# A routed feed-forward kernel: its units in five lists instead of two, and its results fetched back while the last units run

## Chip, cores and metric

The kernel runs on one core of one Trainium2 chip. The metric is the device time of one execution in microseconds (us). Three runs of the kernel before gave 451.24, 451.63 and 452.98 us, median 451.63 us. The profiled execution is another one and took 446.93 us.

## What is computed

Cut to what matters (B = 8, S = 1024, D = 128, E = 8 experts, H = 512; 8 x 1024 = 8192 tokens):

```python
x = x + gnn(layernorm(x), adj, ...)          # touches only the first 25 of each 1024 tokens
xt = layernorm(x).reshape(8192, 128)
probs = softmax(xt @ Wr + br)                 # router: 8 experts
top_p, top_idx = top_k(probs, 2)              # two experts for each token
weights = top_p / top_p.sum(-1)
xe = layernorm(xt) * ln_g[e] + ln_b[e]
h = gelu(xe @ W1[e] + b1[e])                  # 128 -> 512
y = h @ W2[e] + b2[e]                         # 512 -> 128
out = (weights[:, :, None] * y[chosen]).sum(1)
return x + out.reshape(8, 1024, 128)
```

The kernel computes y only for the two chosen experts: 16384 rows of 128 numbers.

## The kernel before

**Three stages.** (1) The tokens are taken in NS = 8 groups of 1024 (128 partitions x B = 8 tiles). For each group the router picks two experts, VectorE works out a place for each of the 2048 copies in a DRAM table `pool` that has a region per expert, and GpSimd sends the rows there with indirect DMAs (`send`, L510). The small graph network runs in between and changes group 7 (`LAST`) alone. (2) The rows of `pool` are worked off in NU = 71 units of 256 consecutive rows, each of one expert. (3) Each token's two results, weighted by its gates, are added to its row of `res`, which goes to the output.

**The table of units.** Which 256 rows a unit takes, and so which expert, is a table in `unit_t` that VectorE works out once the last group has its places (L1034 to L1059: a chain of small operations, each of which waits for the one ahead of it through the helper `after`). Before the change the units stand in two lists of eight experts each (V = 16): EARLY = 49 whole units that the first HEAD = 7 groups have filled, and then the rest. SyncE starts the first 48 of them once the rows of seven groups are sent (`head_sent`) and the others once all rows are (`all_sent`).

**One unit.** SyncE loads 256 rows (`load`, L440) and, three units later, their token numbers `kept` (`load_ids`, L453). TensorE transposes the rows (L1307), multiplies them up (L1325) and, two units later, down (L1343, L1348). ScalarE applies gelu (L685) and makes the first half of its fp16 part (L693). VectorE copies the transposed rows (L1075), makes the second half and the rest (L1084, L1093) and adds the bias to the result (L1112, L1119). GpSimd scatters the 256 result rows to the DRAM tensor `picked` at their token numbers, with two indirect DMAs for a unit (`store`, L567). Buffers go round in UNROLL = 6 slots: `load` of unit u waits until unit u-6 is transposed, and `load_ids` of unit u until the stores of unit u-6 have landed. SyncE's program is one queue in order, so that a wait in it holds all that stands behind it.

**The end.** After its last `load_ids` SyncE waits until every store has landed (`all_stored`, L367) and then fetches `picked` back in 16 halves of 512 KB (L466), a group of tokens being two halves. Four groups fit in `yb`, which lies in the tile `shared` over the buffers of the units. ScalarE multiplies the second result of each token by its gate (L708, four instructions for each half), VectorE multiplies the first one and adds it to `res` (L1156, four for each half), waits for ScalarE and adds the other (L1161, one for each half). SyncE then writes the half to the output (L475) and issues the next fetch behind that. ScalarE and VectorE stand in order too: their part of the end follows their last unit.

Of the kernel before, what the change touches and what calls it, by code (L numbers as in the profile page):

```python
# [19 lines left out]
ALU = mybir.AluOpType  # L20
# [4 lines left out]
I32 = mybir.dt.int32  # L25
# [3 lines left out]
P = 128  # L29
# [10 lines left out]
HALVES = 2  # L40
UNIT = HALVES * P
UNROLL = 6
IDS_LAG = 3
HEAD = 7
# [19 lines left out]
def build(nc, x, adj, gW1, gb1, gW2, gb2, fusion, Wr, br, ln_g, ln_b, W1, b1, W2, b2,  # L64
          both_in, member_in, out):
    B, S, D = x.shape
# [11 lines left out]
    assert PASSES >= 3 and REST >= 3  # L78
    CAP = N + UNIT

    EARLY = (2 * HEAD * (S // (S // P)) * B - E * (UNIT - 1) + UNIT - 1) // UNIT
    EARLY_PASSES = EARLY // UNROLL
    assert 2 < EARLY_PASSES < PASSES
    V = 2 * E

# [5 lines left out]

    NS = S // P
    LAST = NS - 1

    def tile_of(g):
        return (g + 1) % NS

# [6 lines left out]
    with ExitStack() as ctx:  # L104
        def sb(name, shape, dt=F32):
            return ctx.enter_context(nc.sbuf_tensor(name, shape, dt))

        def sem(name):
            return ctx.enter_context(nc.semaphore(name))
# [60 lines left out]
        ct_i = sb("ct_i", [1, E], I32)  # L170
        runs_i = sb("runs_i", [P, 2, E], I32)
        runs = sb("runs", [P, 2, E])
        upto = sb("upto", [P, 1 + V])
        before = sb("before", [P, V])
        origin = sb("origin", [P, V + 1])
# [141 lines left out]
        stored = [sem(f"stored{k}") for k in range(NB)]  # L317
        y_in = [sem(f"y_in{k}") for k in range(YB)]
        scaled = sem("scaled")
# [43 lines left out]
        def at_end(k, lag, by=1, less=0):  # L363

            return by * (PASSES + 1 + (k - lag) // UNROLL) - less

        def all_stored(eng):  # L367
            for k in range(UNROLL):
                eng.wait_ge(stored[k], 16 * HALVES * (PASSES + (k < REST)))

        @block.sync
        def _(sp):
# [83 lines left out]

            unit_loop(sp, load, mid=EARLY_PASSES, between=all_sent)
            for lag in range(IDS_LAG, 0, -1):
                load_ids(NU - lag, REST, lag, at_end)


            all_stored(sp)
            half = [slice(h * B // 2, (h + 1) * B // 2) for h in range(2)]

            def fetch(g, h):
                sp.dma_start(yb[:, g % YB, half[h], :], picked_tiles[tile_of(g)][:, half[h], :]  # L466
                             ).then_inc(y_in[g % YB] if h else x_in[g], 16)
# [115 lines left out]
        def _(act):  # L583
# [115 lines left out]
            for g in range(NS):  # L699
                for h in range(2):  # L700
                    if h:
                        act.wait_ge(y_in[g % YB], 16 * (g // YB + 1))
                    else:
                        act.wait_ge(x_in[g], 32)
                    for b in range(h * B // 2, (h + 1) * B // 2):
                        n = g * B + b
                        y = yb[:, g % YB, b, D:2 * D]
                        ins = act.activation(y, y, ACT.Copy, scale=gate[:, 1, n:n + 1])  # L708
                    ins.then_inc(scaled, 1)

        @block.vector
        def _(ve):
# [45 lines left out]
            ve.memset(upto[:, 0:1], 0.0)  # L758
            ve.memset(before[:, 0:E], 0.0)
# [4 lines left out]
            ve.memset(e_step[:, E - 1:E], -float(E - 1))  # L764
            ve.memset(e_step[:, V - 1:V], 0.0)
# [269 lines left out]
            ve.tensor_copy(ct_i[0:1, :], base[0:1, NS, :])  # L1035
            after(ve.tensor_tensor(runs_i[:, :, :], base[:, HEAD:NS + 1:NS - HEAD, :], less[:, :, :], ALU.subtract))
            after(ve.tensor_scalar(runs_i[:, :, :], runs_i[:, :, :], UNIT.bit_length() - 1, None, ALU.logical_shift_right))
            after(ve.tensor_copy(runs[:, :, :], runs_i[:, :, :]))
            after(ve.tensor_tensor_scan(upto[:, 1:1 + E], ones[:, 0:E], runs[:, 0, :], 0.0, ALU.mult, ALU.add))
            after(ve.tensor_scalar(upto[:, 1:1 + E], upto[:, 1:1 + E], float(EARLY), None, ALU.min))  # L1040
            after(ve.tensor_tensor(before[:, E:V], upto[:, 1:1 + E], upto[:, 0:E], ALU.subtract))
            after(ve.tensor_tensor(runs[:, 1, :], runs[:, 1, :], before[:, E:V], ALU.subtract))
            after(ve.tensor_tensor_scan(upto[:, 1 + E:1 + V], ones[:, 0:E], runs[:, 1, :], float(EARLY), ALU.mult, ALU.add))
            after(ve.tensor_tensor(shift[:, :], before[:, :], upto[:, 0:V], ALU.subtract))
            for i in range(2):
                ins = ve.scalar_tensor_tensor(origin[:, i * E:(i + 1) * E], shift[:, i * E:(i + 1) * E], float(UNIT),
                                              e_start[:, :], ALU.mult, ALU.add)
            after(ins)
            after(ve.tensor_tensor(shift[:, :], origin[:, 1:V + 1], origin[:, 0:V], ALU.subtract))
# [98 lines left out]
            for g in range(NS):  # L1148
                for h in range(2):
                    if h:  # L1150
                        ve.wait_ge(y_in[g % YB], 16 * (g // YB + 1))
                    else:
                        ve.wait_ge(x_in[g], 32)
                    for b in range(h * B // 2, (h + 1) * B // 2):
                        n = g * B + b
                        ins = ve.scalar_tensor_tensor(res[:, g, b, :], yb[:, g % YB, b, 0:D],  # L1156
                                                      gate[:, 0, n:n + 1], res[:, g, b, :], ALU.mult, ALU.add)
# [3 lines left out]
                    ve.tensor_tensor(to, to, yb[:, g % YB, h * B // 2:(h + 1) * B // 2, D:2 * D], ALU.add).then_inc(summed, 1)  # L1161

# [238 lines left out]
```

## Time and profile before

| | us |
|---|---|
| median of three runs (451.24 to 452.98) | 451.63 |
| the profiled execution | 446.93 |
| its span, first to last instruction | 445.2 |
| in it, VectorE busy | 346.6 |
| in it, TensorE matmuls busy | 307.4 |

The span is 1.7 us less than the profiled execution's own time, and that execution is 4.7 us below the median. In the profile a row of the timeline has its start in us from the span's start, then its length in us, the engine, the source line, what it writes and reads, and how often it stands there in a row; what follows in brackets is idle time of the engine just ahead of it. DVE is VectorE, ACT is ScalarE, POOL is GpSimd, PE is TensorE and SPq is the queue of transfers that SyncE issues. Times in SPq rows are those of the issuing, not of the transfer.

### The profile page before, as it was taken

How to read it: one execution, taken by the hardware profiler on the slowest of the kernel's cores; microseconds unless marked ns; L12 is line 12 of the kernel's file. 1: busy time of each engine (PE TensorE's matmuls, PEld its weight loads, DVE VectorE, ACT ScalarE, POOL GpSimd, SP SyncE). 2: the span in 40 equal slices, each digit the busy share in tenths (PEclk: the TensorE clock that was granted, in tenths of full speed). 3: DMA queues.
4: the chain of work that ended last, by engine and by line, in shares of the span. 5: the costliest groups of instructions: out<-in, count | busy, mean ns of one | idle time of the engine just before them, and what ended most of it. 6: DMA issues, size and time to landing. Idle time of an engine off the chain costs nothing.

```text
span 445.2 us, 10973 instructions
## 1 busy us (share of the span) xinstructions
PE 307.4 (69%) x2726; PEld 267.0 (60%) x2727; DVE 346.6 (78%) x889; ACT 298.0 (67%) x607; POOL 290.5 (65%) x302
## 2 busy tenths in 40 slices
PE   0465066996779041399799999999999999960000
PEld 0443054894666031178689999999999999950000
DVE  6666956724178599369799999999999999980995
ACT  2475295537900472188699999999999999950853
POOL 2025777777777778757777787777777777773000
PEclk9999999957585555599999999999999999995555
DMA  6898111111111211445443333333333333213999
GB/s 184 221 333 239 48 56 48 56 53 48 55 52 49 63 43 48 150 102 124 113 96 93 95 97 96 104 92 91 84 96 94 79 89 75 61 44 100 353 369 312
DMA packets 73554, 51.24 MB, mean 115 GB/s; under 512 B 26829, under 2 KB 68125, under 8 KB 73526
## 3 DMA queue, kind: packets, MB, share of 16 engines
q1 hardware_dynamic: 64886, 34.06, 29.2%
q0 software_dynamic: 8640, 16.87, 11.7%
q8 instruction: 10, 0.16, 0.1%
q14 instruction: 18, 0.15, 0.1%
HBM read 28.56 MB, written 23.14 MB: 116 GB/s over the span
## 4 chain that ended last, share of the span: by engine, by line
PE 56%; DVE 21%; SPq 7%; issue 5%; DMA 5%; ACT 4%; POOL 1%; POOLq 0%; DVEq 0%; ACTq 0%
PE bank L1325 18%; PE bank L1343 12%; PE bank L1348 6%; PE bank L1220 4%; PE bank L1307 3%; PE bank L1229 3%; DVE res L1156 3%; DVE stats L859 3%; PE bank L1248 2%; DMA shared<-picked 2%; DVE res L1161 2%; PE bank L1198 2%; PE bank L1187 2%; PE bank L1206 1%; PE bank L1207 1%
## 5 line engine op out<-in xcount | busy, mean ns | idle before, releaser
L567 POOL DMA_INDIRECT picked<-shared,kept x142 | 157.1, 1107 | 43.6 <-issue 43.3
L517 POOL DMA_INDIRECT pool<-rows,pos x128 | 129.1, 1009 | 64.2 <-issue 37.2
L685 ACT ACTIVATE shared<-bank,b1T,scl 128x256 f32<-128x256 f32 x284 | 136.9, 562 | 18.0 <-PE bank L1325 12.0
L1343 PE MATMUL bank<-w2p,shared 128*128 x568 | 105.3, 273 | 2.3 <-DVE shared L1093 2.3
L1325 PE MATMUL bank<-shared,w1p 128*128 128x256 f16 x852 | 106.4, 275 | 0.5 <-ACT shared L685 0.4
L1093 DVE SCALAR_TENSOR_TENSOR shared<-shared,scl 128x1024 f16<-128x1024 f32 x71 | 90.7, 1278 | 0.4 <-ACT shared L693 0.3
L1348 PE MATMUL bank<-w2p,shared 128*128 x568 | 89.8, 219 | 0.0
L1325 PEld LDWEIGHTS bank<-shared,w1p 128*128 x852 | 80.3, 98 | 10.6 <-issue 1.8
L1220 PE MATMUL bank<-ident,xt 128*128 128x128 f32 x64 | 22.8, 460 | 58.1 <-ACT xt L609 58.0
L1343 PEld LDWEIGHTS bank<-w2p,shared 128*128 128x128 f16 x568 | 55.5, 98 | 8.5 <-issue 2.9
L1348 PEld LDWEIGHTS bank<-w2p,shared 128*128 128x128 f16 x568 | 55.5, 98 | 1.7
L693 ACT ACTIVATE shared<-shared,scl 128x512 f16<-128x512 f32 x71 | 51.3, 722 | 6.7
L1220 PEld LDWEIGHTS bank<-ident,xt 128*128 128x128 f32 x64 | 12.0, 193 | 67.6 <-issue 60.5
L1112 DVE SCALAR_TENSOR_TENSOR shared<-bank,scl,xtT 128x256 f32<-128x256 f32 x71 | 34.3, 483 | 5.3 <-PE bank L1343 2.3
L708 ACT ACTIVATE shared<-shared,gate 128x128 f32<-128x128 f32 x64 | 20.4, 390 | 23.7 <-DMA shared<-picked 23.7
L1084 DVE TENSOR_SCALAR shared<-shared,scl 128x512 f16<-128x512 f32 x71 | 34.5, 486 | 1.8 <-ACT shared L685 1.8
L1307 PE MATMUL bank<-ident,shared 128*128 128x128 f16 x284 | 28.1, 223 | 8.5 <-DMA shared<-pool 8.5
L1119 DVE SCALAR_TENSOR_TENSOR shared<-bank,scl,shared 128x256 f32<-128x256 f32 x71 | 33.9, 477 | 0.1
L1075 DVE COPY shared<-bank 128x512 f16<-128x512 f16 x70 | 29.0, 415 | 5.0 <-PE bank L1307 5.0
L913 DVE TENSOR_TENSOR base<-bank,base 128x8 f32<-128x8 f32 x8 | 1.3, 166 | 38.6 <-PE bank L1240 38.6
L1229 PE MATMUL bank<-wr_sb,xtT 128*128 128x8 f32 x128 | 29.6, 362 | 2.2 <-ACT xtT L618 2.0
L1229 PEld LDWEIGHTS bank<-wr_sb,xtT 128*128 128x128 f32 x128 | 28.4, 328 | 3.4 <-ACT xtT L618 2.3
(195 smaller groups left out, 376.0 us busy)
## 6 DMA issues: line engine op xcount, KB each, us to landing
shared<-pool SPq DMA_DIRECT2D x71, 129.0 KB
shared<-picked SPq DMA_DIRECT2D x16, 512.0 KB, 6.7
res<-in_x_dram SPq DMA_DIRECT2D x8, 512.0 KB, 6.3
out_dram<-res SPq DMA_DIRECT2D x16, 256.0 KB, 6.0
picked<-shared,kept POOLq DMA_INDIRECT x142
w1f<-in_L_ffn_W_dram SPq DMA_DIRECT2D x1, 2048.0 KB, 10.8
w2f<-in_L_ffn_W_dram SPq DMA_DIRECT2D x4, 512.0 KB, 10.2
pool<-rows,pos POOLq DMA_INDIRECT x128, 2.3
```

Of the source, the lines that this page charges most:

```text
L517: po.indirect_dma_start(pool, bass.IndirectOffsetOnAxis(ap=pos[:, g, b, which:which + 1], axis=0), rows[:, g, b, :], None).then_inc(landed ...
L567: po.indirect_dma_start(picked, bass.IndirectOffsetOnAxis(ap=kept[:, n, a:a + 1], axis=0), ob[:, n, a, :], None, bounds_check=2 * N - 1, o ...
L685: ins = act.activation(hf[:, k % 2, c * UNIT:(c + 1) * UNIT], bank[2 * (k % 2) + c // 2][:, (c % 2) * UNIT:(c % 2 + 1) * UNIT], ACT.Gelu, ...
L693: act.activation(hp[:, k % 3, 0, 0:HSPLIT], hf[:, k % 2, 0:HSPLIT], ACT.Copy, scale=scl[:, 1:2]).then_inc(hi_done[k], 1)
L1084: ve.tensor_scalar(hp[:, n % 3, 0, HSPLIT:], hf[:, n % 2, HSPLIT:], scl[:, 1:2], None, ALU.mult).then_inc(halfway[n], 1)
L1093: ve.scalar_tensor_tensor(hp[:, n % 3, 1, :], hf[:, n % 2, :], scl[:, 1:2], hp[:, n % 3, 0, :], ALU.mult, ALU.subtract).then_inc(split_don ...
L1220: mm = pe.transpose(bank[4 + h][:, (b % 4) * P:(b % 4 + 1) * P], xt[:, g % 2, b, :], ident[:, :])
L1229: mm = pe.matmul(bank[6][:, b * E:(b + 1) * E], xtT[:, b * P:(b + 1) * P], wr_sb[:, :], start=True, stop=True)
L1307: mm = pe.transpose(bank[6 + n % 2][:, o:o + P // 2].bitcast(F16), blk[:, n, w:w + D // 2].bitcast(F16), ident16[:, :])
L1325: mm = pe.matmul(o, w1p[:, bass.ds(w + (2 * c + wa) * P, P)], bT[:, k % 2, xa * UNIT:(xa + 1) * UNIT], start=(m == 0), stop=(m == 2))
L1343: return pe.matmul(o[:, a * UNIT:(a + 1) * UNIT], hp[:, n % 3, 0, s], w2p[:, bass.ds(w + 2 * c * P, 2 * P)], start=(c == 0 and a == 0), st ...
L1348: return pe.matmul(o[:, a * UNIT:a * UNIT + P], hp[:, n % 3, 1, s], w2p[:, bass.ds(w + 2 * c * P, P)], start=False, stop=False)
```

## The change

The units stand in five lists of eight experts (V = 40): whole units that hold rows of the first six groups, the other whole units of the first seven groups (both together again EARLY = 49), what is left that holds rows of the first six groups, what is left that holds rows of the first seven, and the rest. So the results of groups 0 to 5 are complete when the first MOST = EARLY + E = 57 units are stored, and those of group 6 when ALL_BUT_ONE = 63 are. The number of units stays 71. The fetched results no longer go over the units' buffers: all eight groups have a place of their own, in `w1f` and `w2f` (the fp32 weights, which no one reads in the units) and in `rows` (whose rows are all sent by then). SyncE fetches groups 0 to 6 between and behind its last three `load_ids`, and only group 7 after the last store; the fetches between the output writes are gone.

```diff
-    V = 2 * E
+    LISTS = 5
+    V = LISTS * E
+    MOST = EARLY + E
+    ALL_BUT_ONE = (2 * LAST * (S // (S // P)) * B + E * (UNIT - 1)) // UNIT
...
-        YB = 4
-        take = carver(SHARED)
-        yb = take(YB * B * 2 * D).rearrange("p (k b w) -> p k b w", k=YB, b=B)
+        free = [w1f[:, :], w2f[:, :], rows[:, :, :, :].rearrange("p n b w -> p (n b w)")]
+        Y = B * 2 * D
+        yb = [free[min(g // 2, 2)][:, (g % 2 + 2 * (g // 6)) * Y:(g % 2 + 2 * (g // 6) + 1) * Y].rearrange("p (b w) -> p b w", b=B)
+              for g in range(NS)]
...
+            def fetch(g):
+                for h in range(2):
+                    sp.dma_start(yb[g][:, half[h], :], picked_tiles[tile_of(g)][:, half[h], :]
+                                 ).then_inc(last_in if h and g == LAST else x_in[g], 16)
+            def stored_below(n):
+                for k in range(UNROLL):
+                    sp.wait_ge(stored[k], 16 * HALVES * len(range(k, n, UNROLL)))
+            stored_below(MOST)
+            fetch(0)
+            fetch(1)
             for lag in range(IDS_LAG, 0, -1):
                 load_ids(NU - lag, REST, lag, at_end)
-            all_stored(sp)
...
-            for g in range(YB):
-                for h in range(2):
-                    fetch(g, h)
+                fetch(2 + IDS_LAG - lag)
+            fetch(2 + IDS_LAG)
+            stored_below(ALL_BUT_ONE)
+            fetch(LAST - 1)
+            stored_below(NU)
+            fetch(LAST)
             for g in range(NS):
                 for h in range(2):
                     sp.wait_ge(summed, 2 * g + h + 1)
                     sp.dma_start(out_tiles[tile_of(g)][:, half[h], :], res[:, g, half[h], :]).then_inc(out_sent, 16)
-                    if g + YB < NS:
-                        fetch(g + YB, h)
```

ScalarE and VectorE now wait for a whole group where they waited for a half, except in group 7. Their instructions at the end are the same ones in number, shape and order.

On SyncE's queue, behind its last `load`, stood this (names: `kept` holds the token numbers of a unit, `stored0` to `stored5` are the six slots' counts of landed stores, `summed` counts VectorE's finished halves):

```order
L453 ISA [waits stored3]
L453 DMA kept<-pool 128x2x1
L448 TENSOR_LOAD unit_t
L448 ISA x2
L453 ISA [waits stored4]
L453 DMA kept<-pool 128x2x1
L466 DMA shared<-picked 128x4x256 [waits stored3,stored4,stored2,stored5,stored1,stored0]
L466 DMA shared<-picked 128x4x256 x7
L475 DMA out_dram<-res 128x4x128 [waits summed]
L466 DMA shared<-picked 128x4x256
```

The last two rows are the start of eight pairs of an output and a fetch. Now the same queue, from the token numbers of unit 67 on, stands so:

```order
L456 ISA [waits stored1]
L456 DMA kept<-pool 128x2x1
L466 DMA w1f<-picked 128x4x256 [waits stored3,stored4,stored2,stored5,stored1,stored0]
L466 DMA w1f<-picked 128x4x256 x3
L451 TENSOR_LOAD unit_t
L451 ISA x2
L456 ISA [waits stored2]
L456 DMA kept<-pool 128x2x1
L466 DMA w2f<-picked 128x4x256 x2
```

And it ends so, from the token numbers of unit 70 on:

```order
L456 ISA [waits stored4]
L456 DMA kept<-pool 128x2x1
L466 DMA rows<-picked 128x4x256 x4
L466 DMA rows<-picked 128x4x256 [waits stored3,stored4,stored2,stored5,stored1,stored0]
L466 DMA rows<-picked 128x4x256
L466 DMA rows<-picked 128x4x256 [waits stored3,stored4,stored2,stored5,stored1,stored0]
L466 DMA rows<-picked 128x4x256
L487 DMA out_dram<-res 128x4x128 [waits summed] x16
```

Fourteen of the sixteen fetches moved ahead of the wait for the last store, eight of them ahead of the token numbers of unit 70 (groups 0 to 3), and no fetch is left among the outputs.

On VectorE the chain that makes the table of units stood so, from the counts of units per expert (`runs`) to their first rows (`origin`):

```order
L1038 CAST runs<-runs_i 128x16
L1039 SCALAR_TENSOR_TENSOR upto<-ones,runs 128x8
L1040 TENSOR_SCALAR upto<-upto 128x8
L1041 TENSOR_TENSOR before<-upto 128x8
L1042 TENSOR_TENSOR runs<-runs,before 128x8
L1043 SCALAR_TENSOR_TENSOR upto<-ones,runs 128x8
L1044 TENSOR_TENSOR shift<-before,upto 128x16
L1046 SCALAR_TENSOR_TENSOR origin<-shift,e_start 128x8 x2
```

Now, from the copy behind the same cast to the running sum over all five lists:

```order
L1053 COPY done_by<-runs 128x8
L1054 TENSOR_TENSOR counts<-runs 128x8
L1055 SCALAR_TENSOR_TENSOR firsts<-ones,counts 128x8
L1056 TENSOR_SCALAR firsts<-firsts 128x8
L1057 TENSOR_TENSOR done_by<-firsts 128x8
L1058 TENSOR_TENSOR counts<-runs,done_by 128x8
L1059 SCALAR_TENSOR_TENSOR counts<-ones,counts 128x8
L1060 TENSOR_SCALAR firsts<-counts,firsts 128x8
L1061 TENSOR_TENSOR counts<-firsts 128x8
L1062 TENSOR_TENSOR done_by<-done_by,counts 128x8
L1063 TENSOR_TENSOR done_by<-runs,done_by 128x16
L1066 SCALAR_TENSOR_TENSOR upto<-ones,counts 128x40
```

(L1065, a subtraction 128x40, stands ahead of the last row.) Behind it `shift`, `origin`, `shift` and `per_v` follow as before, 40 wide instead of 16, `origin` in one instruction instead of two.

## Rows read from the trace of the kernel before

**Rows 1.** The page: busy time of engines (share, instructions), and the span's slices.

```profile
PE 307.4 (69%) x2726; PEld 267.0 (60%) x2727; DVE 346.6 (78%) x889; ACT 298.0 (67%) x607; POOL 290.5 (65%) x302
PE   0465066996779041399799999999999999960000
GB/s 184 221 333 239 48 56 48 56 53 48 55 52 49 63 43 48 150 102 124 113 96 93 95 97 96 104 92 91 84 96 94 79 89 75 61 44 100 353 369 312
```

**Rows 2.** The chain that ended last, in order of time, from 404 us on.

```profile
404.95 2.09 DMA picked<-shared,kept
407.18 3.65 DMA shared<-picked
410.86 1.28 ACT shared L708 x4
...
432.50 6.23 DMA shared<-picked
...
440.14 0.69 DVE res L1161
```

**Rows 3.** Waits from 407 us on: who, for what, total us, times, longest.

```profile
DVE res L1156 <- DMA shared<-picked: 10.7, 1, 10.7
```

**Rows 4.** Timeline of VectorE and ScalarE: last unit instructions, then the end's halves.

```profile
395.21 0.72 ACT L693 ACTIVATE shared<-shared,scl 128x512 f16<-128x512 f32 x1
399.68 0.48 DVE L1119 SCALAR_TENSOR_TENSOR shared<-bank,scl,shared 128x256 f32<-128x256 f32 x1
412.85 1.13 DVE L1156 SCALAR_TENSOR_TENSOR res<-shared,gate,res 128x128 f32<-128x128 f32 x4
414.01 0.69 DVE L1161 TENSOR_TENSOR res<-res,shared 128x512 f32<-128x512 f32 x1
430.60 1.13 DVE L1156 SCALAR_TENSOR_TENSOR res<-shared,gate,res 128x128 f32<-128x128 f32 x4
```

**Rows 5.** Groups of instructions by line from 407 us on.

```profile
L708 ACT ACTIVATE shared<-shared,gate 128x128 f32<-128x128 f32 x64 | 20.4, 390 | 23.7 <-DMA shared<-picked 23.7
```

**Rows 6.** Timeline of VectorE and SyncE's queue while the table is made.

```profile
176.51 0.17 DVE L1038 CAST runs<-runs_i 128x16 f32<-128x16 int32 x1
176.72 0.17 DVE L1039 TENSOR_TENSOR_SCAN upto<-ones,runs 128x8 f32<-128x8 f32 x1
181.55 0.36 SPq L414 DMA_DIRECT2D xtT<-in_L_ffn_b_dram  x1
183.04 4.14 SPq L440 DMA_DIRECT2D shared<-pool  x4
```

**Rows 7.** Busy time by stretch: PE, PEld, DVE, ACT, POOL, then clock, DMA share, GB/s.

```profile
186.00:380.00 194.00, 189.60 (x2084) 171.31 (x2085) 181.80 (x323) 172.70 (x327) 148.95 (x136) 0.99 0.40 97
421.00:433.00 12.00, 0.00 (x0) 0.00 (x0) 11.70 (x34) 7.16 (x23) 0.00 (x0) 0.50 1.11 370
```

**Rows 8.** Timeline of SyncE's queue: last load, last token numbers, first eight fetches.

```profile
381.40 0.34 SPq L440 DMA_DIRECT2D shared<-pool  x1
382.88 8.94 SPq L453 DMA_DIRECT2D kept<-pool  x4
407.18 6.85 SPq L466 DMA_DIRECT2D shared<-picked  x8
```

**Rows 9.** Timeline of ScalarE: first and eighth half fetched.

```profile
410.86 1.28 ACT L708 ACTIVATE shared<-shared,gate 128x128 f32<-128x128 f32 x4 [14.92 <-DMA shared<-picked]
421.44 1.28 ACT L708 ACTIVATE shared<-shared,gate 128x128 f32<-128x128 f32 x4 [0.15 <-DMA shared<-picked]
```

**Rows 10.** Timeline of GpSimd's stores, one with VectorE's L1093 beside it.

```profile
344.48 0.98 POOL L567 DMA_INDIRECT picked<-shared,kept  x1 [0.30 <-issue]
344.90 1.28 DVE L1093 SCALAR_TENSOR_TENSOR shared<-shared,scl 128x1024 f16<-128x1024 f32 x1
398.51 0.98 POOL L567 DMA_INDIRECT picked<-shared,kept  x1 [0.30 <-DVE shared L1119]
403.66 0.98 POOL L567 DMA_INDIRECT picked<-shared,kept  x1 [0.30 <-issue]
```

More of the change, by code:

```diff
@@ L79, in build @@
     CAP = N + UNIT
+    NS = S // P
+    LAST = NS - 1
     EARLY = (2 * HEAD * (S // (S // P)) * B - E * (UNIT - 1) + UNIT - 1) // UNIT
@@ L83, in build @@
     assert 2 < EARLY_PASSES < PASSES
-    V = 2 * E
+    LISTS = 5
+    V = LISTS * E
+    MOST = EARLY + E
+    ALL_BUT_ONE = (2 * LAST * (S // (S // P)) * B + E * (UNIT - 1)) // UNIT
+    assert HEAD == LAST and MOST < ALL_BUT_ONE < NU
     HSPLIT = HC * UNIT // 2
@@ L89, in build @@
     K = NG * HALF
-    NS = S // P
-    LAST = NS - 1
     def tile_of(g):
@@ L170, in build @@
         ct_i = sb("ct_i", [1, E], I32)
-        runs_i = sb("runs_i", [P, 2, E], I32)
-        runs = sb("runs", [P, 2, E])
+        runs_i = sb("runs_i", [P, 4, E], I32)
+        runs = sb("runs", [P, 4, E])
+        firsts = sb("firsts", [P, 1 + 2 * E])
+        done_by = sb("done_by", [P, LISTS + 1, E])
+        counts = sb("counts", [P, V])
         upto = sb("upto", [P, 1 + V])
-        before = sb("before", [P, V])
         origin = sb("origin", [P, V + 1])
@@ L317, in build @@
         stored = [sem(f"stored{k}") for k in range(NB)]
-        y_in = [sem(f"y_in{k}") for k in range(YB)]
+        last_in = sem("last_in")
         scaled = sem("scaled")
@@ L457, in _ @@
             unit_loop(sp, load, mid=EARLY_PASSES, between=all_sent)
+            half = [slice(h * B // 2, (h + 1) * B // 2) for h in range(2)]
+            def fetch(g):
[8 more added lines that the diff above has]
+            fetch(1)
             for lag in range(IDS_LAG, 0, -1):
                 load_ids(NU - lag, REST, lag, at_end)
-            all_stored(sp)
[L463 to L467, printed above, removed]
-            for g in range(YB):
-                for h in range(2):
-                    fetch(g, h)
+                fetch(2 + IDS_LAG - lag)
[4 more added lines that the diff above has]
+            fetch(LAST)
             for g in range(NS):
@@ L758, in _ @@
             ve.memset(upto[:, 0:1], 0.0)
-            ve.memset(before[:, 0:E], 0.0)
+            ve.memset(firsts[:, 0:1], 0.0)
+            ve.memset(done_by[:, 0, :], 0.0)
             ve.memset(origin[:, V:V + 1], float(2 ** 20))
@@ L763, in _ @@
             ve.tensor_scalar(less[:, 1, :], e_start[:, :], -float(UNIT - 1), None, ALU.add)
-            ve.memset(e_step[:, E - 1:E], -float(E - 1))
+            ve.memset(e_step[:, :].rearrange("p (l e) -> p l e", e=E)[:, 0:LISTS - 1, E - 1:E], -float(E - 1))
             ve.memset(e_step[:, V - 1:V], 0.0)
@@ L1035, in _ @@
             ve.tensor_copy(ct_i[0:1, :], base[0:1, NS, :])
-            after(ve.tensor_tensor(runs_i[:, :, :], base[:, HEAD:NS + 1:NS - HEAD, :], less[:, :, :], ALU.subtract))
+            ve.tensor_tensor(runs_i[:, 0, :], base[:, HEAD, :], less[:, 0, :], ALU.subtract)
+            after(ve.tensor_tensor(runs_i[:, 1:4, :], base[:, HEAD - 1:NS + 1, :], less[:, 1:2, :].to_broadcast([P, 3, E]), ALU.subtract))
             after(ve.tensor_scalar(runs_i[:, :, :], runs_i[:, :, :], UNIT.bit_length() - 1, None, ALU.logical_shift_right))
@@ L1038, in _ @@
             after(ve.tensor_copy(runs[:, :, :], runs_i[:, :, :]))
[L1039 to L1048, printed above, removed]
+            ve.tensor_copy(done_by[:, 5, :], runs[:, 3, :])
+            after(ve.tensor_tensor(counts[:, 0:E], runs[:, 0, :], runs[:, 1, :], ALU.min))
@@ new lines, in _ @@
+            after(ve.tensor_tensor_scan(firsts[:, 1:1 + E], ones[:, 0:E], counts[:, 0:E], 0.0, ALU.mult, ALU.add))
+            after(ve.tensor_scalar(firsts[:, 1:1 + E], firsts[:, 1:1 + E], float(EARLY), None, ALU.min))
+            after(ve.tensor_tensor(done_by[:, 1, :], firsts[:, 1:1 + E], firsts[:, 0:E], ALU.subtract))
+            after(ve.tensor_tensor(counts[:, 0:E], runs[:, 0, :], done_by[:, 1, :], ALU.subtract))
+            after(ve.tensor_tensor_scan(counts[:, E:2 * E], ones[:, 0:E], counts[:, 0:E], 0.0, ALU.mult, ALU.add))
@@ new lines, in _ @@
+            after(ve.tensor_scalar(firsts[:, 1 + E:1 + 2 * E], counts[:, E:2 * E], firsts[:, E:E + 1], float(EARLY), ALU.add, ALU.min))
+            after(ve.tensor_tensor(counts[:, 0:E], firsts[:, 1 + E:1 + 2 * E], firsts[:, E:2 * E], ALU.subtract))
+            after(ve.tensor_tensor(done_by[:, 2, :], done_by[:, 1, :], counts[:, 0:E], ALU.add))
+            after(ve.tensor_tensor(done_by[:, 3:5, :], runs[:, 1:3, :], done_by[:, 2:3, :].to_broadcast([P, 2, E]), ALU.max))
+            flat = done_by[:, :, :].rearrange("p l e -> p (l e)")
@@ new lines, in _ @@
+            after(ve.tensor_tensor(counts[:, :], flat[:, E:V + E], flat[:, 0:V], ALU.subtract))
+            after(ve.tensor_tensor_scan(upto[:, 1:1 + V], ones[:, 0:V], counts[:, :], 0.0, ALU.mult, ALU.add))
+            after(ve.tensor_tensor(shift[:, :], flat[:, 0:V], upto[:, 0:V], ALU.subtract))
+            after(ve.scalar_tensor_tensor(origin[:, 0:V].rearrange("p (l e) -> p l e", e=E), shift[:, :].rearrange("p (l e) -> p l e", e=E), float(UNIT),
+                                          e_start[:, :].rearrange("p (l e) -> p l e", l=1).to_broadcast([P, LISTS, E]), ALU.mult, ALU.add))
@@ L1149, in _ @@
                 for h in range(2):
-                    if h:
-                        ve.wait_ge(y_in[g % YB], 16 * (g // YB + 1))
+                    if g < LAST:
+                        ve.wait_ge(x_in[g], 48)
+                    elif h:
+                        ve.wait_ge(last_in, 16)
                     else:
```

15 lines of the change are left out of this document (7 added, 8 removed).

## The prediction

> **What bounds the kernel now.** I read the page's slices first: TensorE is busy at nine tenths from slice 18 to slice 35 and idle in the last four, where the rate of transfers rises to between 312 and 369 GB/s [rows 1]. So the span has a compute stage and, behind it, an end that belongs to something else. Over the units TensorE is busy for 189.60 of 194.00 us at a granted clock of 0.99 [rows 7]: whatever delays its start there delays the end by as much, and nothing else in the units can be gained.
>
> The chain of waits, read from 404 us on, says what the end is [rows 2]: the last scatter goes out at 404.95 and takes 2.09 us to land, SyncE issues the first fetch at 407.18, and 3.65 us later ScalarE and VectorE can begin. VectorE's last unit instruction ends at 399.68 + 0.48 = 400.16 [rows 4], its first one of the end starts at 410.86: 10.70 us idle, all of it put down to the fetch [rows 3]. From then on it works on 16 halves, each four L1156 and one L1161, until 440.14 + 0.69 = 440.83 [rows 2], and 4.37 us later the last output has landed and the span of 445.2 ends.
>
> Those 16 halves take 440.83 - 410.86 = 29.97 us. Where the data is there in time, a half takes (430.60 - 412.85) / 10 = 1.775 us, and from its first L1156 to the end of its L1161 414.70 - 412.85 = 1.85 us [rows 4], so 15 x 1.775 + 1.85 = 28.48 us would do. The other 1.5 us are waits for the last four fetches, which share the engines with the outputs; the chain shows one of them, 6.23 us at 432.50 [rows 2].
>
> **Part 1: the fetches move ahead.** What this removes is the idle time ahead of VectorE's first half and the 1.5 us of late fetches, if the fetches come in time. VectorE still has to end its units; call the wait between the last unit instruction and the first half 0.1 us. The gain is 10.70 - 0.1 + 1.5 = 12.1 us, and the end is then VectorE's own chain of 28.5 us and the 4.37 us of the last output, which both stay.
>
> Is the data there? The rows that follow are in times of the profile before. SyncE issues its last load at 381.40 and the token numbers of unit 67 at 382.88 [rows 8]; the latter has by then waited for the stores of unit 61, so the wait for 57 units passes at once. One fetch half costs 6.85 / 8 = 0.856 us of issuing [rows 8]. So groups 0 and 1 are issued from 383.5 to 386.9. The first half took 3.65 us to arrive [rows 2], and further ones followed every (421.44 - 410.86) / 7 = 1.51 us, which is 347 GB/s [rows 9]. Group 0 has thus landed at about 388.7 and group 1 at 391.7. Groups 2 and 3 go out behind the token numbers of units 68 and 69, group 4, 5 and 6 behind those of unit 70. In the old trace the four issues of token numbers end at 382.88 + 8.94 = 391.82 [rows 8], held there by stores that have to land; with two groups issued in between I put the last one at 394.4 and group 6's second half at 399.5. At 3.0 us a group, the queue then delivers group 3 at 397.7 and group 6 at about 406. VectorE needs group g at 400.3 + 3.55 g, so group 1 at 403.8, group 3 at 410.9 and group 6 at 421.6: the spare time is never under 11 us. ScalarE is free from 395.93 [rows 4] and needs 64 x 0.390 = 25.0 us for all its work [rows 5], so it stays ahead of VectorE, which ends at 428.7. Group 7 is fetched when the last store has landed, at 407.18 as before, and needs 3.65 + 1.5 = 5.2 us: there at 412.4, wanted at 425.1. No transfer bounds the end any longer.
>
> What is moved costs elsewhere. SyncE's issuing of 14 fetches, 12 us, now stands around the last three token numbers. All unit loads have been issued ahead of it, so TensorE waits for none of it. GpSimd needs the token numbers: it starts unit 68's store at 398.51 and unit 70's at 403.66 [rows 10]. On the queue those of unit 68 stand behind 2 MB and those of unit 70 behind 4 MB, so they land at about 391.8 and 397.8, some 6 us ahead of use. I cost this at nothing; if the cover goes, the stores come later, and the last fetch has the 12.7 us found above to lose before VectorE notices. Beside the fetches ScalarE and VectorE work at the speed that they have now: their 0.390 us for one L708 and 1.13 us for four L1156 were taken while transfers ran at 370 GB/s [rows 4, 5, 7]. Two waits for a whole group instead of a half cost nothing where whole groups lie ready.
>
> **Part 2: the longer table.** From `runs_i` to the table, 15 steps of the chain become 22. A step is 176.72 - 176.51 = 0.21 us [rows 6]: 7 x 0.21 = 1.47 us. Two instructions beside the chain (a second difference and a copy) come in and one of `origin` goes, 0.07 us net. Some ten operations are 40 wide instead of 16 or 8, which no row shows at this width; at about 0.025 us each, 0.25 us. Together 1.8 us. In front of it lies a cover: the transfer of a bias, issued at 181.55 for 0.36 us, is followed by the first load of rows only at 183.04 [rows 6]. The gap holds the reading of the table and perhaps a wait for the rows sent; when the first four loads go out they are 4.14 / 4 = 1.04 us apart, so that of the 1.13 us behind the bias at most 0.2 can be cover. Cost 1.6 us, with bounds of 1.0 (wider operations free, cover 0.5) and 2.4 (the scan over 40 at three times its 0.17). It comes in ahead of TensorE's stretch and delays everything after it. One more memset at the start of the program lies under the first loads and is free.
>
> **The sum.** -12.1 + 1.6 = -10.5 us on a span of 445.2, so 434.7, and 436.4 for the profiled execution of 446.93. The median of the runs is 451.63; I take the same difference off it: **441.1 us**.
>
> **Rivals.** (a) *The fetches don't keep 347 GB/s beside the stores.* VectorE reaches group 6 at 421.6 and group 7 at 425.1. At half the rate (6 us a group from 385.7 on) group 6 would land near 428 and group 7 at 433.7, 8.6 us late: the gain shrinks to 12.1 - 8.6 = 3.5, less 1.6 for the table, 449.7, and for rates between it is anything from there to the forecast. Against it: the stores beside them are 128 KB in 2.6 us at most, 50 GB/s.
>
> (b) *VectorE's halves and GpSimd's last stores hold each other up.* Stores of units 69 and 70 now run while VectorE adds, which they never do in this trace. If a store of 0.98 us held VectorE for its whole length, the five left after 400 us would cost 4.9 us: 446.0. The nearest row speaks against it: L1093, too, reads two tiles of SBUF, starts in the middle of a store (344.90 against 344.48), and neither is longer than elsewhere, 1.28 and 0.98 us [rows 10]. The Trainium skill (SBUF — State Buffer, Who interferes with whom) says that VectorE and GpSimd share a pair of ports and that a VectorE instruction with two SBUF inputs contends with a GpSimd instruction that reads SBUF; by that rule the time would be this rival's 446, and the rows so far give it little.
>
> (c) *Slower: the token numbers starve.* The token numbers of unit 70 queue behind 4 MB. If the queue ran at the 97 GB/s that it carries during the units [rows 7], 4.19 MB would take 43.2 us from 385.7, and they would land at 430.5 with the table's 1.6. Then unit 70's store (2.6), its landing (2.1), group 7's fetch (5.3), two halves (3.6) and the last output (4.4) follow: 448.5, or 3.3 us more than now, 454.9. It decides below some 105 GB/s, where the token numbers land after 427.2. Against it: 97 is what the units ask for; the same queue moved 347 GB/s of the same transfers at the end.
>
> (d) *The fetches don't get ahead*, since the wait for 57 units holds SyncE until late. Then only the table's 1.6 us stay: 453.2. The order on SyncE speaks against it: it has waited for unit 61's stores already.
>
> **Chances.** Forecast 0.82, (a) 0.06, (b) 0.05, (c) 0.04, (d) 0.03. A measurement here can tell some 0.5%, 2.3 us, from no change: faster is below 449.4. The forecast, (b) and most of (a) lie there: 0.91. Same: the rest of (a), (d): 0.05. Slower: (c): 0.04. The forecast's own range is 439.5 (table 1.0, the last output quicker by 1 us with no other transfers about) to 443; I take in (b) and the nearer half of (a): 438.5 to 446.5.
>
> **What would show it.** In the profile after: VectorE's idle time ahead of its first half of the end under 1 us; sixteen halves in 28.5 us with no wait for a fetch; ScalarE at work from about 397; the fetches' rows from 385 on; the first load of rows 1.6 us later than now, near 184.6; GpSimd's last stores at the same distance from VectorE's last unit instruction as now. It is wrong if TensorE or VectorE in the last eight units shows new idle time, if four L1156 take longer than 1.13 us, or if ScalarE is still waiting for a fetch beyond group 1.

## The result and the profile after

The changed kernel took 436.86 us (435.64 to 440.05, 4 runs) against 451.44 us (449.83 to 452.98, 4 runs): ratio 0.9688, 95% interval 0.9624 to 0.9753. Two later comparisons of the same kernel gave 0.9678 (0.9624 to 0.9731) and 0.9668 (0.9625 to 0.9712). That is 14.6 us less where 10.5 were forecast; the direction was right, but 436.86 lies under the range's lower end of 438.5.

The page after, in the lines that answer to [rows 1]:

```profile
span 436.0 us, 10988 instructions
PE   0564165998488314159889999999999999998000
GB/s 181 223 335 259 43 56 48 51 49 49 55 50 49 60 47 42 53 168 109 116 109 99 94 97 94 97 97 93 93 98 91 94 88 91 97 113 319 313 264 218
```

TensorE now works up to slice 37 of 40, and the transfers' peak begins in the slices in which it still works. Before, they came one after the other. VectorE's timeline (start, length, line, tiles) at the seam, which answers to [rows 4], and at its last half:

```profile
404.36 0.48 DVE L1140 SCALAR_TENSOR_TENSOR shared<-bank,scl,shared 128x256 f32<-128x256 f32 x1
404.76 1.13 DVE L1179 SCALAR_TENSOR_TENSOR res<-w1f,gate,res 128x128 f32<-128x128 f32 x4
405.93 0.69 DVE L1184 TENSOR_TENSOR res<-res,w1f 128x512 f32<-128x512 f32 x1
...
432.58 0.69 DVE L1184 TENSOR_TENSOR res<-res,rows 128x512 f32<-128x512 f32 x1
```

The last unit instruction ends at 404.84 and the first half starts at 404.76: the 10.70 us of [rows 3] are gone. The halves take 433.27 - 404.76 = 28.51 us and the last output lands 2.73 us later. Side by side, in us:

| | before | after |
|---|---|---|
| first load of rows issued | 183.04 | 185.98 |
| VectorE's last unit instruction ends | 400.16 | 404.84 |
| idle ahead of the first half | 10.70 | none |
| sixteen halves | 29.97 | 28.51 |
| from there to the span's end | 4.37 | 2.73 |
| span | 445.2 | 436.0 |

The end, from VectorE's last unit instruction to the last output, shrank from 45.04 to 31.16 us, by 13.9. But VectorE's units also ended 4.7 us later: 2.9 us because the first load of rows went out later, and the rest between that load and the thirteenth unit's result. So the two spans differ by 9.2 us only, where the medians differ by 14.6. That gap between traces and medians was the first question for the experiments.

The waits from 404 us on (who, for what, total, times, longest), against [rows 3]:

```profile
ACT rows L720 <- DMA rows<-picked: 1.9, 1, 1.9
POOL picked L577 <- DMA kept<-pool: 0.3, 1, 0.3
```

VectorE waits for no fetch. ScalarE waits for the last group alone. The second row is the rival (c) at work for 0.3 us: GpSimd waited for the token numbers of a unit. SyncE's queue, against [rows 8]:

```profile
387.44 0.59 SPq L456 DMA_DIRECT2D kept<-pool  x1
388.28 2.11 SPq L466 DMA_DIRECT2D w1f<-picked  x4
391.85 0.56 SPq L456 DMA_DIRECT2D kept<-pool  x1
392.45 2.19 SPq L466 DMA_DIRECT2D w2f<-picked  x2
398.12 0.56 SPq L456 DMA_DIRECT2D kept<-pool  x1
398.73 1.15 SPq L466 DMA_DIRECT2D w2f<-picked  x2
400.65 0.55 SPq L456 DMA_DIRECT2D kept<-pool  x1
401.25 14.59 SPq L466 DMA_DIRECT2D rows<-picked  x8
415.89 17.78 SPq L487 DMA_DIRECT2D out_dram<-res  x16
```

The first fetch goes out 16.6 us ahead of VectorE's last unit instruction. Between groups 2 and 3 SyncE stands for some 3.5 us, as the token numbers of unit 69 wait for the stores of unit 63. The rate of transfers in 40 slices of the stretch from 386 to 436 us shows what that does:

```profile
GB/s 45 100 20 266 354 342 365 382 326 350 263 156 325 363 327 350 349 355 352 338 327 242 32 6 169 332 331 345 348 340 345 345 336 318 300 135 134 210 121 89
```

Each slice is 1.25 us. Where the queue has work it carries 325 to 382 GB/s (300 to 318 in the 34th and 35th slices, as the row of outputs drains); twice it runs low or dry: in the 12th slice, after SyncE's stand, and in the 23rd and 24th, while SyncE waits for the last stores. In the last five slices only outputs move, at 89 to 210 GB/s: nothing is queued up behind VectorE's halves any more.

### The profile page after: what moved, and what is told of

It is laid out like the page before. It is cut to its first block, busy times and chain, and to the rows that moved or that the text cites. A ratio compares the mean times of both kernels' runs of the same rounds, so it can differ in the third digit from the quotient of the medians.

```text
span 436.0 us, 10988 instructions
## 1 busy us (share of the span) xinstructions
PE 309.0 (71%) x2726; PEld 268.6 (62%) x2727; DVE 346.9 (80%) x898; ACT 296.9 (68%) x607; POOL 290.2 (67%) x302
## 4 chain that ended last, share of the span: by engine, by line
PE 40%; POOL 26%; issue 13%; DVE 8%; SPq 7%; DMA 3%; ACT 1%; DVEq 0%; ACTq 0%; POOLq 0%
POOL pool L527 26%; PE bank L1348 18%; PE bank L1366 12%; PE bank L1371 6%; DVE res L1179 4%; PE bank L1330 3%; SPq L456 2%; DMA pool<-rows,pos 2%; SPq L435 1%; SPq L443 1%; SPq L451 1%; DVE stats L872 1%; DMA res<-in_x_dram 1%; DMA shared<-pool 1%; SPq L430 1%
## 5 line engine op out<-in xcount | busy, mean ns | idle before, releaser
L577 POOL DMA_INDIRECT picked<-shared,kept x142 | 152.6, 1075 | 50.3 <-issue 49.7
L527 POOL DMA_INDIRECT pool<-rows,pos x128 | 133.3, 1042 | 64.3 <-issue 37.2
L695 ACT ACTIVATE shared<-bank,b1T,scl 128x256 f32<-128x256 f32 x284 | 137.2, 563 | 19.9 <-PE bank L1348 14.1
L1252 PEld LDWEIGHTS bank<-wr_sb,xtT 128*128 128x128 f32 x128 | 28.4, 327 | 3.4 <-ACT xtT L628 2.3
L1330 PEld LDWEIGHTS bank<-ident,shared 128*128 128x128 f16 x284 | 21.7, 99 | 12.3 <-issue 6.6
```

Source lines behind the costliest of these rows:

```text
L527: po.indirect_dma_start(pool, bass.IndirectOffsetOnAxis(ap=pos[:, g, b, which:which + 1], axis=0), rows[:, g, b, :], None).then_inc(landed ...
L577: po.indirect_dma_start(picked, bass.IndirectOffsetOnAxis(ap=kept[:, n, a:a + 1], axis=0), ob[:, n, a, :], None, bounds_check=2 * N - 1, o ...
L695: ins = act.activation(hf[:, k % 2, c * UNIT:(c + 1) * UNIT], bank[2 * (k % 2) + c // 2][:, (c % 2) * UNIT:(c % 2 + 1) * UNIT], ACT.Gelu, ...
L1252: mm = pe.matmul(bank[6][:, b * E:(b + 1) * E], xtT[:, b * P:(b + 1) * P], wr_sb[:, :], start=True, stop=True)
L1330: mm = pe.transpose(bank[6 + n % 2][:, o:o + P // 2].bitcast(F16), blk[:, n, w:w + D // 2].bitcast(F16), ident16[:, :])
```

## The experiments

**The kernel before, three more traces** (no edit). The question was where an ordinary execution of it loses the 3 to 4 us that separate its median from its first trace.

> The kernel before, unchanged, for a second trace. The change took 14.6 us off the median of the runs (451.44 to 436.86) but only 9.2 us off the profiled span (445.2 to 436.0), and the profiled execution of before (446.93) was 2.9 us quicker than any of its other runs. Theory T1: an ordinary execution of before loses some 3 to 5 us in its end, which the first trace happened not to show: the new trace has 41 to 43 us from the last store's landing to the span's end where the first has 38.2 (407.04 to 445.2), with VectorE's last unit instruction at about 400 again. Theory T2: it loses them ahead of the end, so that the change cannot give them back and the 14.6 is in part chance: the last unit instruction ends at 403 to 405 and the end takes 38 us as before.

> The kernel before again, for a third trace. Two traces so far (446.9 and 448.6) lie 3 to 4 us under the median of its 23 other runs (451.3), and both show 45.0 us from VectorE's last unit instruction to the span's end. T1 (ordinary executions lose 3 to 5 us in the end): a trace of 450 or more with 48 to 50 us there. T2 (they lose them ahead of it, in the start or in the first ten units, whose loads come late): the same 45 us in the end, whatever the time, and the last unit instruction at 404 to 406 where the time is 450 or more.

> The same once more, for a fourth trace; expectations as for the third.

They took 448.55, 452.81 and 452.84 us (spans 446.8, 451.1, 451.1). The seam in the third trace, and then in the fourth:

```profile
405.52 0.48 DVE L1119 SCALAR_TENSOR_TENSOR shared<-bank,scl,shared 128x256 f32<-128x256 f32 x1
416.75 1.14 DVE L1156 SCALAR_TENSOR_TENSOR res<-shared,gate,res 128x128 f32<-128x128 f32 x4 [10.74 <-DMA shared<-picked]
```

```profile
404.02 0.48 DVE L1119 SCALAR_TENSOR_TENSOR shared<-bank,scl,shared 128x256 f32<-128x256 f32 x1
416.60 1.14 DVE L1156 SCALAR_TENSOR_TENSOR res<-shared,gate,res 128x128 f32<-128x128 f32 x4 [12.09 <-DMA shared<-picked]
```

From the last unit instruction to the span's end these are 451.1 - 406.0 = 45.1 and 451.1 - 404.5 = 46.6 us, against 45.0 in the first trace and 44.9 in the second. So T2 holds: the end is the same to 0.2 us in three traces of four, and what differs is when the units end, 400.16, 401.86, 406.00 and 404.50. The trace from which I predicted has the earliest. Part of the reason stands in SyncE's waits, of the second trace and of the third (who, for what, total, times, longest):

```profile
SPq L419 <- DMA pool<-rows,pos: 2.8, 1, 2.8
```

```profile
SPq L419 <- DMA pool<-rows,pos: 3.3, 1, 3.3
```

With the table ready, SyncE still waited for the rows of seven groups to be sent. In the first and the fourth trace this wait does not appear: there the table is last, and in the fourth its chain starts at 179.32 us where the other three have 175.3 to 176.3.

**The changed kernel, two more traces** (no edit).

> The changed kernel, unchanged, for a second trace and a closer interval. T1: ratio about 0.968 again (437), the end from VectorE's last unit instruction to the span's end at 31.2 us as in the first trace (404.84 to 436.0). T2: with more runs the ratio moves to about 0.977 (441), which is what the first profile's steps add up to. Both expect the first load of rows at 185.5 to 186.5.

> The changed kernel once more, beside the two others on the same chip: 436 to 437.5, ratio 0.967 to 0.969, 31 us from VectorE's last unit instruction to the span's end, and the first load of rows 1.5 to 2 us behind the bias transfer.

436.93 and 436.0 us. From the last unit instruction to the span's end: 435.1 - 403.98 = 31.1 and 433.4 - 401.89 = 31.5 us, with 31.2 in the first. The end is 31.3 us on average against 45.4 in the four traces of before: 14.1 us. The ratio did not move to 0.977; T2 was right on where executions differ and wrong to expect that the 14.6 us would shrink.

**The lists alone.** The edit gives the changed kernel the old end back:

```diff
+        YB = 4
+        yb = take(YB * B * 2 * D).rearrange("p (k b w) -> p k b w", k=YB, b=B)
...
+            for lag in range(IDS_LAG, 0, -1):
+                load_ids(NU - lag, REST, lag, at_end)
+            for k in range(UNROLL):
+                sp.wait_ge(stored[k], 16 * HALVES * (PASSES + (k < REST)))
+            for g in range(YB):
+                for h in range(2):
+                    fetch(g, h)
```

> The five lists and their longer table, with the end of the kernel before (fetches into the units' buffers, all behind the last store, and between the outputs). Prediction's step for the table: 1.6 us slower than before. The first trace after the change shows the table's chain 1.86 us longer and the first load of rows 2.9 us later: so 1.9 to 3 us slower, 1.004 to 1.007. Rival: the order of the units itself costs time in the units (stores that land in other places, other experts in a row): 5 us or more, 1.011, and VectorE's period per unit above 2.85 us.

452.6 us against 451.34: ratio 1.0042 (1.0014 to 1.0069), which is 1.9 us (0.6 to 3.1), though the medians differ by 1.3 only. The period of a unit is 2.85 us as before, so the order of the units costs nothing; the end takes 450.6 - 405.4 = 45.2 us. That leaves the table as what is paid in this run.

**All fetches late, into the dead buffers.**

```diff
-            stored_below(MOST)
-            fetch(0)
-            fetch(1)
...
+            stored_below(NU)
+            for g in range(NS):
+                fetch(g)
```

> The changed kernel, but all sixteen fetches behind the last store, into the dead buffers, one after the other and none between the outputs. By the prediction's sum, VectorE's 10.7 us of idle time come back and only the 1.5 us of late fetches are saved: 12.1 - 1.5 - 0.1 = 10.5 us above the changed kernel, which is about 447 and 0.990 of before. T1 in the form that fetches and outputs on one queue cost 3 to 5 us more in an ordinary execution than in the profiled one: the same 447. T2: 451, ratio 1.00, since the sum then has only the 1.5 us against the table's 1.9 to 2.9.

453.23 us, ratio 1.0044 (1.0016 to 1.0072): 6 us above the 447 of the sum, and above T2's 451 too. SyncE's queue and VectorE's first half show why:

```profile
410.12 2.06 SPq L466 DMA_DIRECT2D w1f<-picked  x4
412.22 4.75 SPq L466 DMA_DIRECT2D w2f<-picked  x4
417.02 12.00 SPq L466 DMA_DIRECT2D rows<-picked  x8
429.06 17.13 SPq L481 DMA_DIRECT2D out_dram<-res  x16
```

```profile
415.33 1.14 DVE L1173 SCALAR_TENSOR_TENSOR res<-w1f,gate,res 128x128 f32<-128x128 f32 x4 [13.52 <-DMA w1f<-picked]
```

VectorE waits 13.52 us instead of 10.70. In this execution the first fetch goes out 410.12 - 401.81 = 8.3 us behind VectorE's last unit instruction, as in the fourth trace of before; in the first it was 7.0. The other 1.5 us are the second half of the group, for which VectorE now waits too. And no output goes out before SyncE has issued all sixteen fetches at 429.06. The last addition ends at 444.05 and the span 5.35 us later. Separate buffers without an early start are worth nothing (453.2 against the 452.6 of the lists alone); the early start is worth 453.2 - 436.9 = 16 us.

**Three lists instead of five**, all early fetches behind the last token numbers:

```diff
-    LISTS = 5
+    LISTS = 3
...
+            stored_below(ALL_BUT_ONE)
+            for g in range(LAST):
+                fetch(g)
+            stored_below(NU)
+            fetch(LAST)
```

> Three lists instead of five (whole units of the first seven groups, the rest of these, the rest), so that the table's chain has 15 steps again as in the kernel before, 24 wide; groups 0 to 6 are then complete after 63 units, and all their fetches stand behind the token numbers of unit 70, where SyncE arrives when 65 units are stored. Theory: the wait for 57 units never decided when the fetches start, VectorE's halves bound the end and the table's 1.9 us are pure loss: the first load of rows 1.5 to 1.9 us earlier than in the changed kernel, the fetches start 7 us later relative to VectorE's last unit instruction, VectorE still waits for none: 435, ratio 0.964. Rival: the early start is needed, as ScalarE and then VectorE wait for groups 0 and 1: 437 to 439, ratio 0.968 to 0.973, with waits for fetches among VectorE's idle times.

439.26 us, ratio 0.9722 (0.9682 to 0.9763), some 2 us more than the five lists by the medians, with intervals that overlap. The theory fell on both counts: the time, and that the table's length is pure loss. SyncE's queue at the end and its wait at the start:

```profile
397.99 2.07 SPq L464 DMA_DIRECT2D w1f<-picked  x4
400.10 5.14 SPq L464 DMA_DIRECT2D w2f<-picked  x4
405.29 13.13 SPq L464 DMA_DIRECT2D rows<-picked  x8
418.46 16.55 SPq L481 DMA_DIRECT2D out_dram<-res  x16
```

```profile
SPq L420 <- DMA pool<-rows,pos: 3.1, 1, 3.1
```

The shorter table bought nothing in this trace, since SyncE then waited 3.1 us for the sent rows. And with the fetches starting at 398 instead of 388 the outputs begin later and pile up: the last addition is followed by 438.3 - 434.4 = 3.9 us instead of 2.7.

**ScalarE takes both gates in every second half**, on the three lists:

```diff
                         ins = act.activation(y, y, ACT.Copy, scale=gate[:, 1, n:n + 1])
+                        if h:
+                            y = yb[g][:, b, 0:D]
+                            ins = act.activation(y, y, ACT.Copy, scale=gate[:, 0, n:n + 1])
...
+                    if h:
+                        ve.wait_ge(scaled, 2 * g + h + 1)
+                        after(ve.tensor_tensor(to, to, yb[g][:, h * B // 2:(h + 1) * B // 2, 0:D], ALU.add))
```

> As the three lists, and in every second half ScalarE multiplies both results by their gates, so that VectorE has two additions there (2 x 0.61 us) instead of four multiply-additions and one addition (1.775 us): 8 x 0.5 = 4 us less on VectorE, and 32 x 0.3 = 9.5 us more on ScalarE, which the trace after the change shows done 12 us ahead of VectorE. If VectorE's own work bounds the end: 3 to 4 us less than the three lists, 431 to 432, ratio 0.956. If the transfers or the last store do (group 7 can be fetched only behind it): the same time as the three lists, with VectorE waiting.

439.88 us, ratio 0.9732 (0.9693 to 0.9772): nothing against the three lists. VectorE's last rows:

```profile
431.13 0.69 DVE L1169 TENSOR_TENSOR res<-res,rows 128x512 f32<-128x512 f32 x1 [0.31 <-ACT rows L717]
431.86 0.69 DVE L1177 TENSOR_TENSOR res<-res,rows 128x512 f32<-128x512 f32 x1
```

VectorE is done at 432.55, and the span ends at 437.7, 5.15 us later. The transfers set the end: the first fetch went out at 397.5, and from 400 to 436 us the queue carried 296 to 382 GB/s without a gap. The 12.6 MB of fetches and outputs would take 36 us at 347 GB/s. So whether VectorE or the transfers bound the end hangs on when the fetches start.

**The same edit on the changed kernel**, whose fetches start earlier.

> The changed kernel (five lists, early fetches), with the two additions in VectorE's second halves and both gates there on ScalarE. In the three-list kernel the same edit gave nothing (439.9 against 439.3): there all fetches start some 7 us before VectorE's last unit instruction, and VectorE's last addition was followed by 5.2 us of outputs against 3.9 without the edit: 12 MB of fetches and outputs at 347 GB/s are 36 us from their start. Theory: in the changed kernel the fetches start 16 us before it, so the transfers have the time and VectorE's halves bound the end; the edit then takes 3 to 4 us off: 433, ratio 0.959. Rival: the transfers bound the end here too: the same 436 to 437, with the span ending 5 us or more behind VectorE's last addition.

434.1 us, ratio 0.9637 (0.959 to 0.9684), 1.9 us under the changed kernel's 436.0 beside it; the intervals overlap. It is the quickest of all by its median. In its trace the first second half stands so:

```profile
403.57 1.13 DVE L1187 SCALAR_TENSOR_TENSOR res<-w1f,gate,res 128x128 f32<-128x128 f32 x4
404.74 0.69 DVE L1191 TENSOR_TENSOR res<-res,w1f 128x512 f32<-128x512 f32 x1
405.35 0.68 DVE L1183 TENSOR_TENSOR res<-res,w1f 128x512 f32<-128x512 f32 x1
406.07 0.69 DVE L1191 TENSOR_TENSOR res<-res,w1f 128x512 f32<-128x512 f32 x1
...
428.30 0.69 DVE L1191 TENSOR_TENSOR res<-res,rows 128x512 f32<-128x512 f32 x1
```

The halves take 428.99 - 403.57 = 25.4 us instead of 28.5 and the last output 3.0: the end is 28.4 us. In the changed kernel VectorE's halves do bound the end, as the prediction had it; the 3 us of the trace came to 1.9 in the medians.

**A longer table.**

```diff
-            after(ve.tensor_copy(runs[:, :, :], runs_i[:, :, :]))
+            for _ in range(10):
+                after(ve.tensor_copy(runs[:, :, :], runs_i[:, :, :]))
```

> The changed kernel with nine more steps of 0.21 us (the same cast again) in the table's chain: 1.9 us, as much as the five lists themselves added. In the four traces of the kernel before, the first load of rows follows the bias transfer by 1.49 us where the table comes last (first and fourth) and by 4.2 and 4.8 us where the rows of seven groups come last (second and third). Theory: the lists' own 1.9 us went into that cover in most executions and used it up, so that these 1.9 us are paid in full: 1.5 to 2.2 us slower than the changed kernel, 438.5 to 439, and the first load 1.49 us behind the bias transfer. Rival: the cover is larger still and the time stays within 0.5 us. Rival of the prediction: no cover at all in either step.

438.2 us, ratio 0.9725 (0.968 to 0.9771), 2.2 us more than the 436.0 beside it, with overlapping intervals. The ten casts take 2.40 us in its trace where one takes 0.18, so the chain is 2.2 us longer. Its rows, and then those of the changed kernel from the same comparison:

```profile
185.72 0.68 DVE L1081 CAST unit_t<-bank 1x512 int32<-1x512 f32 x1 [1.17 <-PE bank L1318]
186.43 0.36 SPq L417 DMA_DIRECT2D xtT<-in_L_ffn_b_dram  x1
187.91 4.13 SPq L443 DMA_DIRECT2D shared<-pool  x4
```

```profile
182.94 0.68 DVE L1080 CAST unit_t<-bank 1x512 int32<-1x512 f32 x1 [1.17 <-PE bank L1317]
183.65 0.36 SPq L417 DMA_DIRECT2D xtT<-in_L_ffn_b_dram  x1
185.13 4.16 SPq L443 DMA_DIRECT2D shared<-pool  x4
```

In both the first load follows the bias transfer by 1.48 us, with no wait for sent rows between: here the table is last, and what is added to it delays the first load. It is not always so: in the first trace of the changed kernel SyncE still waited 0.5 us for sent rows.

## Why the prediction missed

**The idle time ahead of the halves** (10.70 less 0.1): right. It is gone, by 10.8 us.

**Sixteen halves in 28.48 us:** right, 28.51 in all three traces of the changed kernel.

**The last output, "which both stay": this is the step that failed.** I had it at 4.37 us and it took 2.73 (2.7 and 3.1 in the other two traces). The 4.37 had been measured while fetches and outputs of the last groups still stood in the queue, which is the very thing that part 1 removes; I named 1 us of it as the far end of a range instead of taking it out of the sum. The experiments tie it to the backlog: 2.7 to 3.1 us where the early fetches leave the queue empty, 3.9 with the three lists, 5.15 and 5.35 where the transfers bound the end. No run changed the backlog alone.

**The table, 1.6 us:** right in the chain, not borne out as a delay, and so the second term that was mis-sized. The chain grew from 5.49 us (176.03 to 181.52) to 7.36 (176.62 to 183.98), by 1.87 where 1.8 was forecast. But "at most 0.2 can be cover" is true of the first trace alone. In two of the four traces of before SyncE waits 2.8 and 3.3 us behind the table for the sent rows, and a longer table would have gone into that wait. On average the first load of rows goes out at 185.2 us in the four traces of before and at 185.3 in the three of the changed kernel, and VectorE's units end 0.4 us later where 1.6 were forecast. The runs do not agree on the price: the lists alone cost 1.9 us (0.6 to 3.1), but the run with all fetches late has the same table, is 2.0 us above before, and its end alone is 2.2 us longer (47.6 against 45.4), which leaves nothing for the table. What the changed kernel pays for it stays open between nothing and the 1.9 us. The rows after, against [rows 6]:

```profile
176.62 0.16 DVE L1048 CAST ct_i<-base 1x8 int32<-1x8 f32 x1
183.30 0.68 DVE L1080 CAST unit_t<-bank 1x512 int32<-1x512 f32 x1 [1.17 <-PE bank L1317]
184.00 0.36 SPq L417 DMA_DIRECT2D xtT<-in_L_ffn_b_dram  x1
185.98 4.14 SPq L443 DMA_DIRECT2D shared<-pool  x4
```

The first load is 2.9 us later than in the first trace of before, not 1.6: the chain started 0.6 us later and was 1.9 longer, and SyncE waited 0.5 us for sent rows behind it.

**The cover of the token numbers, 6 us:** too rosy, and without effect on the time. They waited for stores that landed later beside the fetches, GpSimd in turn waited 0.3 us for them (0.9 in three waits in another trace), and group 7 was fetched at about 415. The 12 us of room behind it took that in, as the prediction said it would.

**The range.** With the terms of the first two traces the sum is -10.8 - 1.5 - 1.6 + 1.9 = -12.0, 439.4 us, 2.5 more than the 436.9 measured; the interval of the ratio allows 434.5 to 440.3. The other traces explain the larger part of the 2.5 us. The end shrank by 14.1 us on average and not by 13.9, as one trace of before had a longer wait ahead of the halves (12.1). VectorE's units ended at 403.1 us on average before and at 403.6 after, 0.4 us later and not 1.9. So -14.1 + 0.4 = -13.7 us, which is 437.7, and the 0.9 us that are left lie well within the interval. Where the units' end wanders can be told from the thirteenth unit's result, here in the first trace before and after:

```profile
236.08 0.48 DVE L1119 SCALAR_TENSOR_TENSOR shared<-bank,scl,shared 128x256 f32<-128x256 f32 x1
240.76 0.48 DVE L1140 SCALAR_TENSOR_TENSOR shared<-bank,scl,shared 128x256 f32<-128x256 f32 x1
```

From there to the last unit's result (399.68 and 404.36) it is 163.6 us in both, and in each of the thirteen traces on record. All that differs lies ahead of it: the first load of rows (183.0 to 186.6 us in the traces of before) and the twelve periods behind the first result (37.3 to 40.2 us over all traces). Whether the change has a part in that, or these few traces happen to fall so, stays open. The range had no room for this spread: it was made of the bounds of two costs and of two rivals.

**The rivals.** (a) fell: 325 to 382 GB/s where the queue had work. (b) fell: GpSimd's stores beside VectorE's halves, after the change:

```profile
405.77 0.99 POOL L577 DMA_INDIRECT picked<-shared,kept  x1 [0.30 <-DMA kept<-pool]
407.06 0.98 POOL L577 DMA_INDIRECT picked<-shared,kept  x1 [0.30 <-issue]
408.35 0.98 POOL L577 DMA_INDIRECT picked<-shared,kept  x1 [0.30 <-issue]
409.64 1.40 POOL L577 DMA_INDIRECT picked<-shared,kept  x1 [0.30 <-issue]
```

Only the last one is longer than in [rows 10], by 0.4 (in the third trace of the changed kernel the last three, by 0.4 to 0.5), and of VectorE's halves there the longest four L1179 took 1.15 us instead of 1.13. The rule of the Trainium skill (SBUF — State Buffer, Who interferes with whom) that was weighed there would have given 446; by it VectorE's two-input instructions contend with GpSimd's instructions that read SBUF, and here they cost neither side more than this. No run shows whether issuing a scatter is such a read, so this is no test of the rule itself. [rows 10] show the short kind of store only: in the units about every second store takes 1.2 to 1.3 us (in the first trace of before the one at 345.77, beside L1075 and L1084), so something does lengthen these by 0.3 us, and no run shows what. (c) came near, as said, and did not decide. (d) fell: the first fetch went out 16.6 us ahead of VectorE's last unit instruction.

## What to carry to other kernels

A duration that was measured under a load is no constant of a plan that removes the load: price it again, the last output of a queue above all. Take the spread of one kernel's executions into the range before the bounds of single costs, and look at a second trace before calling a wait "not there". When transfers start early enough, the compute behind them bounds the end and is worth cutting; when they don't, the same cut gives nothing.

## What the runs showed of the hardware that I had not expected

Beside fetches a scatter lands later. In the old trace the last store's instruction ends at 405.93 and SyncE, which waits for its landing, issues a fetch at 407.18, 1.25 us later [rows 8]; in the run with all fetches late it is 1.25 us too. In the trace after, the instruction ends at 411.04 and the fetch of group 7 goes out at 414.93, 3.9 us later, and in the two other traces of the changed kernel it is 3.7 and 3.0.

SyncE's issuing is paced by the queue. With all fetches late, the first four halves cost 2.06 us of issuing, 0.5 us each, when nothing was queued; the last eight of the sixteen cost 12.00 us, 1.5 us each, which is the 350 GB/s at which they drain. A row of transfers thus holds whatever stands behind it on SyncE, outputs included.

The first ten units don't run at TensorE's pace: the period of VectorE's results is 2.85 us from about the eleventh unit on, with single exceptions, but up to 4.9 us between the fourth and the eighth, where TensorE waits for loads of rows (2.6 us in all from 195 to 235 us in the first trace of before, 2.8 in the first of after). TensorE's clock is not the reason: the granted clock is 1.00, which is 2.4 GHz, from 198 us on in both traces. Which of these waits occur differs from one execution to the next. Twelve periods of 2.85 us would be 34.2 us where the traces have 37.3 to 40.2, so the prediction's "nothing else in the units can be gained" was too strong.
